# Scores from the upper halves of fp32 tiles, and an attention stage whose work is spread anew over four tiles

## The edit

The bf16 scores no longer read the casts qmb and kmb: they read every second 16-bit element of qm and km, the upper halves of the fp32 values; the two casts and their tiles are gone. GpSimd makes xh with one multiplication over the group, where ScalarE made it with four scalings. The first normalisation x1 moves from tile 3 to tile 1 on VectorE, the fourth query copy from tile 0 to tile 1 and the values from tile 1 to tile 2 on ScalarE, the gates from tile 2 to tile 3 on TensorE, and the copy of the logits from the end of tile 3 to tile 0, before xnT.

```diff
--- before.py
+++ after.py
@@ -521,8 +521,6 @@
     xnT = sb("xnT", [P, 2, GT * P])
     qm = sb("qm", [P, 2, GB, 4, L])
     km = sb("km", [P, 2, GB, 2, L])
-    qmb = sb("qmb", [P, 2, GB, 4, L], BF16)
-    kmb = sb("kmb", [P, 2, GB, 2, L], BF16)
     pt = sb("pt", [P, 2, 2, 2, 4 * L])
     rd = sb("rd", [P, 2, H])
     pvs = sb("pvs", [P, 2, 2, P])
@@ -566,12 +564,12 @@
     x2_dst = K["x2_dram"].rearrange("(t p) d -> p t d", p=P)
     (t_b, t_q, t_k, t_v, t_o, t_b2, t_l) = (sem("t_" + n) for n in "b q k v o b2 l".split())
     t_s, t_m, t_st, t_pv, t_tk, e_pv = (sem(n) for n in ("t_s", "t_m", "t_st", "t_pv", "t_tk", "e_pv"))
-    e_qm, e_km, e_xh, e_x2n, e_vb, e_exp, e_mt, e_ct = (
-        sem("e_" + n) for n in "qm km xh x2n vb exp mt ct".split())
-    (d_c, d_max, d_rd, d_ctx, d_xnT, d_qb, d_x3, d_bsb, d_stb, d_xh2, d_bs, d_st,
+    e_qm, e_km, e_x2n, e_vb, e_exp, e_mt, e_ct = (
+        sem("e_" + n) for n in "qm km x2n vb exp mt ct".split())
+    (d_c, d_max, d_rd, d_ctx, d_xnT, d_x3, d_bsb, d_stb, d_xh2, d_bs, d_st,
      d_x1, d_lg) = (sem("d_" + n) for n in
-                    "c max rd ctx xnT qb x3 bsb stb xh2 bs st x1 lg".split())
-    p_c, p_b, p_rsb, p_r, p_x3, p_xh2 = (sem("p_" + n) for n in "c b rsb r x3 xh2".split())
+                    "c max rd ctx xnT x3 bsb stb xh2 bs st x1 lg".split())
+    p_c, p_b, p_rsb, p_r, p_xh, p_x3, p_xh2 = (sem("p_" + n) for n in "c b rsb r xh x3 xh2".split())
     t_xa, d_xa, s_xd = sem("t_xa"), sem("d_xa"), sem("s_xd")
     NZ = SLOTS // GT
     z_dst = K["xs_dram"].rearrange("(t p) d -> p t d", p=P)
@@ -642,7 +640,7 @@
 
                     wait(pool, d_st, g + 3)
                     wait(pool, d_x1, g + 1)
-                    wait(pool, e_xh, g + 1)
+                    wait(pool, p_xh, g + 1)
                     n = (g + 2) * 5
                     pool.tensor_tensor(pw[:, 0], mv[:, par, :, 1], eps[:], ALU.add).then_inc(p_c, 1)
                     wait(pool, p_c, n + 1, 5 * NG)
@@ -663,6 +661,10 @@
                     pool.tensor_tensor(rsb[:], veb[:], nhalf[:], ALU.pow).then_inc(p_rsb, 1)
                 if valid(g + 2):
                     wait(pool, d_x1, g + 3)
+                    wait(pool, p_r, g + 3)
+                    wait(pool, t_b, g + 1)
+                    pool.tensor_tensor(xh[:, par], x1[:, par], r2[:, par].unsqueeze(2).broadcast_to([P, GT, D]),
+                                       ALU.mult).then_inc(p_xh, 1)
                     pool.tensor_tensor(x3[:, bass.ds((g + 2) * GT, GT), :], x1[:, par], cvec_bc,
                                        ALU.add).then_inc(p_x3, 1)
                 if valid(g - 1):
@@ -690,6 +692,14 @@
                 nc.scalar.activation(hs[:, 0, j], first_h[j], ACT.Gelu,
                                      bias=cols[:, C_RB1 + j:C_RB1 + j + 1]).then_inc(f_ge, 1)
 
+            def queries(o, lo, hi):
+
+                for hp in range(lo, hi):
+                    last = nc.scalar.activation(
+                        qm[:, o, :, hp], g0[:].rearrange("p (b q) -> p b q", b=GB), ACT.Identity,
+                        bias=bqm[:, hp:hp + 1], scale=cols[:, C_MQ + hp:C_MQ + hp + 1])
+                return last
+
             def values(g, o):
 
                 wait(act, t_v, g + 2)
@@ -713,9 +723,9 @@
                         nc.scalar.activation(pt[:, q].rearrange("p r b c -> p (r b c)"),
                                              pair[:].rearrange("p r c -> p (r c)"), ACT.Exp).then_inc(e_exp, 1)
                     if t == 1 and valid(g + 1):
+                        queries(o, 3, 4).then_inc(e_qm, 1)
                         wait(act, t_k, g + 2)
                         wait(act, t_st, g * GT, NT)
-                        wait(act, d_qb, g)
                         for h2 in range(2):
                             last = nc.scalar.activation(
                                 km[:, o, :, h2], g1[:].rearrange("p (b k) -> p b k", b=GB), ACT.Identity,
@@ -741,25 +751,12 @@
                             act.wait_ge(s_xd, 16)
                         nc.scalar.copy(pvs[:, t % 2].rearrange("p c q -> p (c q)"), sums).then_inc(e_pv, 1)
                     turned(g, T, t, par)
-                    if t == 1 and valid(g + 1):
+                    if t == 2 and valid(g + 1):
                         values(g, o)
                     if t == 0 and valid(g + 1):
                         wait(act, t_q, g + 2)
                         wait(act, t_st, g * GT, NT)
-                        wait(act, d_qb, g)
-                        for hp in range(4):
-                            last = nc.scalar.activation(
-                                qm[:, o, :, hp], g0[:].rearrange("p (b q) -> p b q", b=GB), ACT.Identity,
-                                bias=bqm[:, hp:hp + 1], scale=cols[:, C_MQ + hp:C_MQ + hp + 1])
-                        last.then_inc(e_qm, 1)
-                    if t == 3 and valid(g + 2):
-                        wait(act, p_r, g + 3)
-                        wait(act, d_x1, g + 3)
-                        wait(act, t_b, g + 1)
-                        for i in range(GT):
-                            last = nc.scalar.activation(xh[:, par, i], x1[:, par, i], ACT.Copy,
-                                                        scale=r2[:, par, i:i + 1])
-                        last.then_inc(e_xh, 1)
+                        queries(o, 0, 3)
             groups(act, step, FIRST, LAST, LO, HI)
 
         @block.vector
@@ -803,23 +800,17 @@
                     T = g * GT + t
                     normalise(T - 1, t + 1)
                     maxima(T, t)
+                    if t == 0 and valid(g - 4, NG - 3):
+                        keep_logits(g - 4)
                     if t == 0:
                         if valid(g + 1):
                             wait(dve, t_b, g + 2)
                             wait(dve, t_v, g)
                             nc.vector.tensor_scalar(xnT[:, o], g1[:], cols[:, C_G1:C_G1 + 1],
                                                     cols[:, C_B1:C_B1 + 1], ALU.mult, ALU.add).then_inc(d_xnT, 1)
-                    if t == 1 and valid(g + 1):
-                        wait(dve, e_qm, g + 2)
-                        wait(dve, t_s, g * GT, NT)
-                        nc.vector.tensor_copy(qmb[:, o].rearrange("p b h q -> p (b h q)"),
-                                              qm[:, o].rearrange("p b h q -> p (b h q)"))
-                        wait(dve, e_km, g + 2)
-                        nc.vector.tensor_copy(kmb[:, o].rearrange("p b h k -> p (b h k)"),
-                                              km[:, o].rearrange("p b h k -> p (b h k)")).then_inc(d_qb, 1)
-                    if t == 3 and valid(g + 2):
+                    if t == 1 and valid(g + 2):
                         wait(dve, p_c, (g + 2) * 5 + 2, 5 * NG)
-                        wait(dve, e_xh, g + 1)
+                        wait(dve, p_xh, g + 1)
                         wait(dve, p_x3, g + 1)
                         for i in range(GT):
                             last = nc.vector.tensor_scalar(x1[:, par, i], x2[:, par, i], mv[:, par, i, 0:1],
@@ -868,8 +859,6 @@
                             last = nc.vector.tensor_scalar(xh2s[:, o, i], x3[:, (g - 1) * GT + i, :],
                                                            mvb[:, i, 0:1], rsb[:, i:i + 1], ALU.subtract, ALU.mult)
                         last.then_inc(d_xh2, 1)
-                    if t == 3 and valid(g - 3, NG - 3):
-                        keep_logits(g - 3)
                     if t == 3 and isinstance(g, int) and g - 2 in (NG - 2, NG - 1):
                         keep_logits(g - 2)
             groups(dve, step, FIRST, LAST, LO, HI)
@@ -888,6 +877,10 @@
             last.then_inc(t_xa, 1)
             warm(10, g1)
             pe.wait_ge(d_xa, 1)
+
+            def upper(rows):
+
+                return rows.bitcast(BF16)[:, 1::2]
 
             def scores_q(T, t, qpar):
 
@@ -901,8 +894,8 @@
                                 c = (b * 2 + hh) * P
                                 last = nc.tensor.matmul(
                                     spair[:, r, c:c + P],
-                                    qmb[rows, qpar, lb + b, 2 * hh:2 * hh + 2].rearrange("p h q -> p (h q)"),
-                                    kmb[rows, qpar, lb + b].rearrange("p h k -> p (h k)"),
+                                    upper(qm[rows, qpar, lb + b, 2 * hh:2 * hh + 2].rearrange("p h q -> p (h q)")),
+                                    upper(km[rows, qpar, lb + b].rearrange("p h k -> p (h k)")),
                                     start=True, stop=True)
                     last.then_inc(t_s, 1)
 
@@ -986,7 +979,7 @@
                     T = g * GT + t
                     scores_k(T, t, par if t < 3 else o)
                     if t == 2 and valid(g + 1):
-                        wait(pe, d_qb, g + 2)
+                        wait(pe, e_km, g + 2)
                     scores_q(T, t, par if t < 2 else o)
                     filling = isinstance(g, int) and g == -1
```

(4 more changed lines are left out.)

## The computation

```python
def reference(x, ctx_1024, ...):
    x = x + autocorrelation_attention(_layernorm(x), ctx_1024, ctx_1024, ...)
    x = x + _L0_ffn_ref(_layernorm(x), ...)
    return x

def _L0_ffn_ref(x, ...):                      # x: 128 sequences, 64 tokens, 128 wide
    xn = _ln(x, ln1_g, ln1_b)
    q, k, v = jnp.split(xn @ Wqkv + bqkv, 3, axis=-1)      # 16 heads of 8
    scores = jnp.einsum('bqhd,bkhd->bhqk', q, k) / jnp.sqrt(jnp.float32(dh))
    attn = jax.nn.softmax(scores, axis=-1)
    ctx = jnp.einsum('bhqk,bkhd->bqhd', attn, v).reshape(b, s, d)
    x = x + ctx @ Wo + bo
    xt = _ln(x, ln2_g, ln2_b).reshape(b * s, d)
    probs = jax.nn.softmax(xt @ gate_w, axis=-1)           # 8 experts, the best one is taken
    moe_out = expert(xt, argmax(probs)) * max(probs)
    rm = gelu(xt @ rW1 + rb1) @ rW2 + rb2
    coef = jax.nn.softmax(xt @ coef_w + coef_b, axis=-1)
    return x + moe_out * coef[:, 0:1] + rm * coef[:, 1:2]
```

## Baseline

| what | value |
|---|---|
| median of 3 runs | 670.85 us (669.39 to 671.22) |
| the profiled execution: its own time, its span | 666.77 us, 665.0 us |
| span 160 to 340 us, one group of the attention | about 20.5 us (the fourth tile's `weighted` starts at 201.98 and 222.53) |
| busy from 200 to 240 us: TensorE, VectorE, ScalarE, GpSimd | 35.29, 30.60, 28.25, 14.47 us |
| mean granted TensorE clock there | 1.00 |

### Its profile

The page is one execution under the profiler, slowest core; times in us unless marked ns, Lnnn a source line. Parts: engine busy times, 40 slices in busy tenths (PEclk is TensorE's granted clock), DMA queues, the critical chain, the costliest instruction groups (busy, mean ns, idle before and its releaser), DMA issues. The chain is left out here.

```text
span 665.0 us, 20105 instructions
## 1 busy us (share of the span) xinstructions
PE 578.6 (87%) x6820; PEld 458.2 (69%) x6822; DVE 464.6 (70%) x1454; ACT 377.8 (57%) x891; POOL 319.3 (48%) x355
## 2 busy tenths in 40 slices
PE   3773788889988889888898887999999999999993
PEld 2552555556655566555565565789999999999993
DVE  7964466778778787787877755874654877777772
ACT  2540477667677667676676744543444456655662
POOL 7530533433234332344233112177775388888885
PEclk9997899999999999999999999999999999999997
DMA  7850642021032220232210131976553355555543
GB/s 192 246 164 5 164 119 66 18 81 58 25 82 80 79 63 24 71 79 79 71 37 18 33 97 65 351 229 192 164 181 107 77 77 65 75 68 68 73 59 29
DMA packets 95649, 63.69 MB, mean 96 GB/s; under 512 B 7267, under 2 KB 86836, under 8 KB 95348
## 3 DMA queue, kind: packets, MB, share of 16 engines
q1 hardware_dynamic: 80756, 49.17, 26.9%
q0 software_dynamic: 12464, 9.19, 9.8%
q10 hardware_dynamic: 2384, 4.74, 1.9%
HBM read 36.23 MB, written 26.85 MB: 95 GB/s over the span
## 5 line engine op out<-in xcount | busy, mean ns | idle before, releaser
L1191 POOL DMA_INDIRECT out<-ysb,number x71 | 113.5, 1599 | 34.4 <-issue 21.3
L1225 ACT ACTIVATE hT<-pair,w1b 128x128 f32<-128x128 f32 x284 | 81.1, 368 | 60.1 <-PE pair L1480 60.1
L713 ACT ACTIVATE pt<-pair 128x1024 f32<-128x1024 f32 x64 | 65.5, 1024 | 47.8 <-PE pair L930 47.3
L778 DVE TENSOR_REDUCE nmx<-spair 128x16 bf16<-128x1024 f32 x64 | 78.2, 1222 | 8.2 <-PE spair L902 5.3
L1185 POOL DMA_INDIRECT xs_dram<-xh,slot x64 | 63.0, 984 | 36.2 <-issue 19.2
L1466 PE MATMUL bank<-w,hT 128*128 x568 | 75.3, 276 | 0.6 <-DVE yb L1371 0.4
L1480 PE MATMUL pair<-xsT,w1b 128*128 128x128 f32 x568 | 75.0, 275 | 0.0
L918 PE MATMUL pair<-qm,km 64*128 64x256 f32 x512 | 72.6, 402 | 0.6 <-issue 0.2
L661 POOL TENSOR_TENSOR veb<-mvb,eps 128x4 f32<-128x4 f32 x16 | 3.2, 200 | 141.8 <-DVE mvb L859 141.8
L1466 PEld LDWEIGHTS bank<-w,hT 128*128 128x128 f32 x568 | 69.0, 192 | 1.2 <-issue 1.2
L1480 PEld LDWEIGHTS pair<-xsT,w1b 128*128 128x128 f32 x568 | 69.1, 192 | 0.0
(11 more groups left out here) (219 smaller groups left out, 1234.2 us busy)
## 6 DMA issues: line engine op xcount, KB each, us to landing
xin<-in_x SPq DMA_DIRECT2D x32, 256.0 KB, 3.6
xs_dram<-blank SPq DMA_DIRECT2D x18, 260.0 KB, 3.9
xsl<-xs_dram SPq DMA_DIRECT2D x36, 130.0 KB, 2.4
cin<-in_ctx SPq DMA_DIRECT2D x16, 256.0 KB, 3.4
x_dram<-x SPq DMA_DIRECT2D x16, 256.0 KB, 2.3
xt_dram<-x2nT SPq DMA_DIRECT2D x16, 256.0 KB, 2.1
xg<-xt_dram SPq DMA_DIRECT2D x16, 256.0 KB, 3.1
x2g<-x_dram SPq DMA_DIRECT2D x16, 256.0 KB, 3.6
```

Source lines behind the costliest of these rows:

```text
L713: nc.scalar.activation(pt[:, q].rearrange("p r b c -> p (r b c)"), pair[:].rearrange("p r c -> p (r c)"), ACT.Exp).then_inc(e_exp, 1)
L778: nc.vector.tensor_reduce(nmx[:, t % 2, :, 0:8], spair[:].rearrange("p r (n k) -> p r n k", k=L), AX.X, ALU.max, negate=True).then_inc(d_m ...
L1191: pool.indirect_dma_start(out, bass.IndirectOffsetOnAxis(ap=number[:, v % YB:v % YB + 1], axis=0), ysb[:, v % YB], None, compute_op=ALU.ad ...
L1225: last = nc.scalar.activation(hT[:, k, j], pair[:, k, j * P:(j + 1) * P], ACT.Gelu, bias=w1b[:, 2 * par + k, FF + j:FF + j + 1])
```

## Timing with the edit

Change in run time: -0.46%.

The changed kernel takes 665.63 us (median of 20 runs, 663.37 to 671.63), the kernel before beside it 669.79 us: a ratio of 0.9954, 95% interval 0.9934 to 0.9973. It is 0.5% faster. One execution can differ from the median by more than that (the profiled ones took 666.77 us before and 665.33 us after), so the profile is read here for what happens inside the attention, and times are compared by the intervals.

A forecast was written before the change was run, and what follows sets the result against it. TensorE, some 88% busy and in order, was taken to bound the attention: about +0.4 us in 13 groups, -0.45 us in the others, about 1 us saved in filling, together +3 us: 674.0 us, range 663 to 681.

The forecast's parts named there:

- First tile: First tile of each attention group: TensorE's ctx wait goes, its xnT wait stays and lengthens; about -0.6 us per group.
- the scalings off the path: Attention stage: the four ScalarE scalings removed per group were said not to be on the path.
- Gates behind the fourth tile's turn: Fourth tile: gate products (0.96 us) leave a free place; TensorE waits, then does them, +0.9 us in 13 groups.
- fixed chain: Fourth tile on VectorE: from the addition to x3 to the end of the maxima, 4.0 us, said to stay.
- Value projection held back by the fourth query copy: Fourth query pass (0.78 us) now follows the exponential and holds back the value projection by about 0.15 us per group.
- Casts and strided reading: Attention: two VectorE casts per group lie off the path, as VectorE is free then; strided reading is taken as free.
- The filling: Filling the pipeline without the casts was said to save about 1 us.
- The other side that the prediction named: Fourth tile's maxima come earlier with TensorE, gates cost nothing, 0.45 us saved in all 16 groups: 663 us; faster 0.30.

## Looking back

### Why the prediction was wrong

The prediction was 674 us, slower than before; the kernel became faster, 665.63 us against 669.79. It rested on two terms for a group of four tiles (a tile is the time from one start of the fp32 scores on TensorE to the next): -0.6 us in the first tile and +0.9 us in the fourth. The measured time lies inside the stated 663 to 681 us, but on the other side of the time before.

**What made it faster.** The first normalisation moved out of the way of tile 0. VectorE used to make it (1.1 us) and the second one at the end of a group, and so came late to the first tile of the next; TensorE waited there. Moved to tile 1, with the rest of the change, it cut the first tile from 6.30 to 5.49 us. With this move alone on the kernel before the first tile took 5.38 us and the kernel 660.83 us, a ratio to the kernel before of 0.9866; with this move alone undone in the changed kernel the first tile took 6.38 us and the kernel 683.73 us, ratio 1.0215, part of it by a lower granted clock in some groups. That is the main cause. The other moves together added no gain to it: the whole change is 4.8 us slower than this move alone.

**First tile: mechanism right, size somewhat low.** The prediction said -0.6 us per group: TensorE's wait for ctx, VectorE's normalised result of a tile (0.64 us), goes, the one for xnT, VectorE's input of the query projection, stays and grows. Measured: -0.81 us in the mean of eight groups. The wait for ctx went and the one for xnT grew from 0.41 to 0.52 us, as said. Not counted were the turn's wait for the maxima, shorter by 0.15 us (0.39 to 0.24), and a wait of a weight load for ScalarE's scaling, 0.20 us in four of nine groups. The prediction had called the scalings off the path. This wait is gone also where the first normalisation was moved alone and ScalarE still scaled, so it needed no GpSimd. With that move alone the wait for xnT stayed at 0.41 us; what GpSimd's scaling and the moved copy of the logits do by themselves was not measured.

**Gates behind the fourth tile's turn: this step failed.** The prediction took VectorE's 4.0 us, from the addition to x3 to the end of the maxima, for a fixed chain, so that TensorE would get there earlier, only wait, and then pay for the gates in full: +0.9 us per group. Measured: tiles 2 and 3 together went from 9.32 to 9.63 us, +0.31. The chain shortened from 3.99 to 3.61 us, because two of its members had been waiting for TensorE: the reciprocal began 0.04 us after TensorE's token transposes ended, the maxima 0.04 us after its scores did. With TensorE early, they came early, by 0.17 and 0.20 us. Also the gates pushed the next scores back by 0.69 us, not 0.9: the time from turn to scores grew from 0.38 to 1.07 us in the mean of eight groups. 0.69 less 0.38 is the measured 0.31 us. That the gates cost something was right: with gates and values put back the two tiles took 9.32 us again and the kernel 659.36 us.

**Value projection held back by the fourth query copy:** forecast +0.15 us, measured +0.05 in tile 1.

**Casts and strided reading:** the prediction took the casts as off the path, and the reading of every second element as free. The bf16 products and their weight loads take 219 and 94 ns before and after, and with the casts gone alone from the kernel before the ratio was 1.0004 (0.9982 to 1.0026). The Trainium skill, "SBUF — State Buffer", section "Door 1: The DMA port swizzle", says that accesses to one 16-byte line need at least two hits for full bandwidth, which lets bf16 stride by up to 8 elements at no price; a stride of two here agrees, by the 219 and 94 ns. Beside the other moves the casts do cost time, by the medians: with them put back into the changed kernel the ratio was 1.0005 (0.9979 to 1.0030) instead of 0.9954 and 0.9950, though its profiled execution had the same tile lengths. More of its executions ran at a lower mean clock (six of ten took 670 us or more, of the changed kernel's two of 32); why stays open. The filling did not gain the 1 us that the casts' going was to bring: the first fp32 scores started at 82.83 us, before at 82.21, with the casts gone alone at 84.16, and in the changed kernel with the casts back at 83.54. These single starts differ by more than the casts could bring, so no saving is shown.

**The sum.** From the first fp32 scores to the last the attention went from 313.34 to 308.24 us: -9.88 us in the first tiles, +0.71 in the second, -9.48 in the third and +13.54 in the fourth. The prediction had -9.6 for the first tiles and about +11.7 for the gates (0.9 in 13 groups), where third and fourth tiles together gave +4.06. That one term is off by 7.6 us, nearly the 8.4 us between the 674 us forecast and the measured 665.6. That this term and the whole miss agree so well is in part luck: in the profiled executions the second tiles gained on the forecast (+0.71 instead of 2.4 us), the first scores came 0.6 us later instead of 1 us earlier, and behind the attention 2.9 us were lost that the prediction did not have. The other side that the prediction named, gates at no price and 663 us, was nearer: the maxima did come earlier with TensorE, but only by 0.38 us of the 0.69 that the gates took.

### What to carry to other kernels

Before a stretch of another engine's work is called a fixed chain, look at what each of its members waited for: a member that begins within some hundredths of a microsecond of the end of a TensorE instruction may move with TensorE, as the two did here, and only the rest is the chain. A job whose result is wanted much later belongs where its engine waits anyway, and not ahead of the job that the next tile waits for: this move was worth 1.3% by itself. When several jobs are moved at once, try each alone: here one of the moves took back part of what another gained, and the most visible part, the reading in place, gave nothing alone (ratio 1.0004).

### What was not expected of the hardware

The second normalisation on VectorE, four instructions of some 335 ns when alone, has single ones above a microsecond while GpSimd works on SBUF (by tile: line, engine, operation, duration ns min/median/max; before, then after).

```profile
L868 DVE TENSOR_SCALAR xh2s<-x,mvb,rsb x36: 332/336/1442, 162.8 to 328.7; 128x128 f32 x32, 128x128 f32<-128x128 f32 x4
```

```profile
L859 DVE TENSOR_SCALAR xh2s<-x,mvb,rsb x36: 332/616/1310, 161.3 to 324.3; 128x128 f32 x32, 128x128 f32<-128x128 f32 x4
```

Before, one GpSimd instruction (x3, 1.33 us) ran beside them and the four took 2.20 us; after, two (xh 1.04 us, x3 1.27 us) did and the four took 2.65 us, ending at the very moment when tile 0 needed VectorE (224.45, where the reciprocal begins at 224.43). With the first normalisation moved alone the four took about 1.6 us. Before, one of them ran from 224.48 to 225.91 us beside a GpSimd instruction that ended at 225.83; after, two ended at 222.70 and 223.93, where GpSimd's ended at 222.62 and 223.85. So each stretched one ended 0.08 us behind the GpSimd instruction beside it. The Trainium skill, "SBUF — State Buffer", section "Who interferes with whom", says that a `tensor_scalar` in a two-port mode and a GpSimd operation lock each other out for whole instructions; the stretching of single instructions to 1310 and 1442 ns agrees, though no view here shows in which mode they ran.

The granted clock fell inside the attention when the first normalisation was put back: 0.58 in the mean from 193.0 to 197.1 us in one group, and 0.50, that is 1.2 of 2.4 GHz, from 194.0 to 197.0, right after TensorE had waited 0.50, 0.39 and 0.48 us within one tile; the query projection took 1.85 instead of 1.12 us. Of eight groups it fell in two, which took 1.6 us longer than the others. The other six had the same three waits at a clock of 1.00, so the waits alone do not explain the fall; what does is open. Where such waits stand, a group can lose more than their length.
